# Joining two recurrences of a chunked triangular solve, from distance eight on, in a two-layer kernel

## The chip, the cores and the metric

The kernel runs on one core of a Trainium2 chip. The metric is the device time of one execution in microseconds, the median of several runs. The five engines of the core are called as the profile calls them: PE (TensorE; PEld is its weight load), DVE (VectorE), ACT (ScalarE), POOL (GpSimd) and SP (SyncE, which here only issues DMAs).

## The reference

The program is two transformer layers: an attention with a triangular solve, a routed mixture of experts, then a second layer of another kind. The change lies in the first attention alone. Its batch is 8, its length T = 512, with 16 heads of 8 channels:

```python
q, k, w = normalised projections of x            # (B, H, T, d); w is also convolved
C = jnp.einsum('bhtd,bhsd->bhts', w, w) * beta[:, :, None, :]
L = jnp.where(tri_s, C, 0.0) + jnp.eye(T)
Rhs = jnp.where(tri_s, jnp.einsum('bhtd,bhjd->bhtj', w, k), 0.0)
A = solve_triangular(L, Rhs, lower=True, unit_diagonal=True)
qw = jnp.where(tri, jnp.einsum('bhid,bhtd->bhit', q, w), 0.0)
S = jnp.einsum('bhid,bhjd->bhij', q, k) - jnp.einsum('bhit,bhtj->bhij', qw, beta[..., None] * A)
logits = S * scale + (G[..., :, None] - G[..., None, :])     # G: a running sum of log-gates
o = jnp.einsum('bhij,bhjd->bhid', softmax(masked logits), v)
```

The solve is a product of rank-one updates over the positions. The kernel cuts the 512 positions into 32 chunks of 16 (C = 16, NC = 32) and works them inside a chunk by distance d = 1 to 15, all chunks at once.

## The kernel before

A tile is 128 partitions (16 heads by 8 channels) by 512 positions. At distance d only the positions that have a partner at that distance within their chunk take part, n = 32 (16 - d) columns: 480 at d = 1, 256 at d = 8, 32 at d = 15. Three recurrences go through the same ring of four steps:

- a product on DVE of two tiles in SBUF: `tU` (weights by keys, L831) and `tX` (weights by `X2`, L837)
- a sum over the 8 channels of each head on PE, a product with the constant `block8` into PSUM, called pU (L1121, bank 0) and pX (L1129, banks 1 and 2)
- an eviction on DVE that multiplies the sum by weights: `yU` (L850) and `yX` (L855)
- an update on POOL that subtracts it: of the keys `K0` (L456, called uU) and of `X2` (L462, called uX)

`X2` holds two tiles of 512 columns: a = 0 the queries and a = 1 the weights. So there are three rings: U for the keys, X0 and X1. The product of distance d + 1 on a ring needs the update of distance d. After the products, DVE also makes `tS` (L819) of queries and keys, which PE gathers by distance (L1108).

The kernel goes through nine stages that are loops of their own on every engine. The first stage does only the front (projections, norms, the rings) of sequence 0. The next is the back (scores, softmax, values) of sequence 0 beside the front of sequence 1. Six iterations of a loop each do the back of sequence b, the front of sequence b + 1 and the routing of sequence b - 1 to the experts. A last stage does what is left. The experts and the second layer follow. The rings so run in eight fronts: one alone and seven woven with a back.

Within a stage each engine's order is fixed: `weave` steps the generators `front`, `back` and the routing in the order of a string per engine, one letter per `yield`. Engines wait for each other by semaphores only. PE's products of the routing share the rings' PSUM banks, and wait at fixed points of the rings (`gaps`, such as `e_yU(8)`, the eviction of U at distance 9, ahead of the count of experts, L1750).

A warm-up product (L207) fills PE in the first stage.

Of the kernel before, what the change touches and what calls it, by code (L numbers as in the profile page):

```python
# [15 lines left out]
C = 16  # L16
NC = T // C
# [210 lines left out]
def layer0_attention(nc, ps, xs, cst, wts, mods, dram, hrows, R):  # L228

    ctx = ExitStack()  # L230
    with ctx:
# [9 lines left out]
        def con(name):  # L241
            lo, hi = CONST[name]
            return cst[:, lo:hi]
# [4 lines left out]
        def chunks(ap):  # L248
            return ap.rearrange("p (c s) -> p c s", s=C)

        NB, LANES, DEPTH, NEAR = 128 // C, 3, 3, C // 2
        DISTANCES = [d for i in range(NEAR) for d in (i, NEAR + i)]
        stats, mv = sb("stats", [128, NT, 6]), sb("mv", [128, NT, 2])
        lnv, rstd = sb("lnv", [128, NT]), sb("rstd", [128, NT])
# [175 lines left out]
        def _(po):  # L430
# [8 lines left out]
            def front(over_back):  # L439
                po.wait_ge(*e_q())  # L440
                po.wait_ge(*e_k())
                nc.gpsimd.tensor_tensor(tS[:, 0, :], qf[:, :], K0[:, :], ALU.mult).then_inc(e_tS.sem, 1)
                yield
                po.wait_ge(*e_w())
                nc.gpsimd.tensor_copy(X2[:, 1, :], wf[:, :]).then_inc(e_uX0.sem, 1)
                yield
                po.wait_ge(*e_yX0())
                nc.gpsimd.tensor_tensor(X2[:, 0, :], qf[:, :], yX[:, 0, :], ALU.subtract).then_inc(e_uX0.sem, 1)
                for d in range(1, C):
                    n = NC * (C - d)  # L450
                    left, right = slice(0, C - d), slice(d, C)
                    yield
                    po.wait_ge(*e_yU(d - 1))
                    po.wait_ge(*e_tS(d - 1))
                    u = chunks(K0[:, :])[:, :, left]
                    nc.gpsimd.tensor_tensor(u, u, yU[:, 0:n].rearrange("p (c s) -> p c s", c=NC),  # L456
                                            ALU.subtract).then_inc(e_uU.sem, 1)
                    for a in range(2):
                        x = chunks(X2[:, a, :])[:, :, right]
                        yield  # L460
                        po.wait_ge(*e_yX(2 * d - 2 + a))
                        nc.gpsimd.tensor_tensor(x, x, yX[:, a, 0:n].rearrange("p (c s) -> p c s", c=NC),  # L462
                                                ALU.subtract).then_inc(e_uX.sem, 1)
# [234 lines left out]
        def _(ve):  # L698
# [18 lines left out]
            def front(tiles, over_back, routing=None):  # L717
# [104 lines left out]
                for d in range(1, C):  # L822
                    n = NC * (C - d)
                    left, right = slice(0, C - d), slice(d, C)
                    yield
                    if d == 1:
                        ve.wait_ge(*e_uX0())
                        ve.wait_ge(*e_k())
                    else:
                        ve.wait_ge(*e_uU(d - 2))  # L830
                    nc.vector.tensor_tensor(by_chunk(tU[:, 0:n]), chunks(wf[:, :])[:, :, right],  # L831
                                            chunks(K0[:, :])[:, :, left], ALU.mult).then_inc(e_tU.sem, 1)
                    for a in range(2):
                        yield
                        if d >= 2:
                            ve.wait_ge(*e_uX(2 * d - 4 + a))
                        nc.vector.tensor_tensor(by_chunk(tX[:, a, 0:n]), chunks(bw[:, :])[:, :, left], chunks(X2[:, a, :])[:, :, right],  # L837
                                                ALU.mult).then_inc(e_tX.sem, 1)
                    if d >= 2:
                        yield from products(d - 1)  # L840
                    if d == 9:
                        yield
                        ve.wait_ge(*e_pS(7))
                        ve.wait_ge(*e_gshift())
                        if over_back:
                            ve.wait_ge(*e_sdT())
                        nc.vector.tensor_tensor(Sd[:, 0, :], ps[:, 3, :], gshift[:, 0, :], ALU.subtract).then_inc(e_sd.sem, 1)
                    yield
                    ve.wait_ge(*e_pU(d - 1))
                    nc.vector.tensor_tensor(by_chunk(yU[:, 0:n]), chunks(bw[:, :])[:, :, right],  # L850
                                            by_chunk(ps[:, 0, 0:n]), ALU.mult).then_inc(e_yU.sem, 1)
                    for a in range(2):
                        yield
                        ve.wait_ge(*e_pX(2 * d - 2 + a))
                        nc.vector.tensor_tensor(by_chunk(yX[:, a, 0:n]), chunks(wf[:, :])[:, :, left],  # L855
                                                by_chunk(ps[:, 1 + a, 0:n]), ALU.mult).then_inc(e_yX.sem, 1)
# [191 lines left out]
        def _(pe):  # L1048
            mm = nc.tensor.matmul

            def front(over_back, routing=False):
# [61 lines left out]
                for d in range(1, C):  # L1113
# [5 lines left out]
                    if over_back and ("U", d) in held:  # L1119
                        pe.wait_ge(*held["U", d])  # L1120
                    mm(ps[:, 0, 0:n], con("block8"), tU[:, 0:n], start=True, stop=True).then_inc(e_pU.sem, 1)  # L1121
                    for a in range(2):
                        yield
                        pe.wait_ge(*e_tX(2 * d - 2 + a))
                        if d >= 2:
# [1627 lines left out]
```

## Time and profile before

| | us |
|---|---|
| median of 3 runs | 2341.49 (2337.08 to 2353.72) |
| the profiled execution | 2352.75 |
| its span, from the first to the last instruction | 2350.6 |
| the first stage's front, then the stage of sequences 0 and 1, begin at | 27.4, 145.3 |
| the six iterations begin at | 323.1, 514.3, 705.4, 896.5, 1087.6, 1278.8 |
| one iteration | 191.1 to 191.2 |
| PE busy over the span | 2062.1 (88%) |
| DVE busy over the span | 1640.6 (70%) |

Each engine runs its own queue in order, so a stretch is as long as the engine whose queue is full there, plus what that engine waits. The granted clock of PE is a share of full speed. Durations of products are from issue to the modelled end and overlap in the pipeline, so what a product costs PE is read from the distance of one start to the next.

### The profile page before, as it was taken

How to read it: one execution, taken by the hardware profiler on the slowest of the kernel's cores; microseconds unless marked ns; L12 is line 12 of the kernel's file. 1: busy time of each engine (PE TensorE's matmuls, PEld its weight loads, DVE VectorE, ACT ScalarE, POOL GpSimd, SP SyncE). 2: the span in 40 equal slices, each digit the busy share in tenths (PEclk: the TensorE clock that was granted, in tenths of full speed). 3: DMA queues.
4: the chain of work that ended last, by engine and by line, in shares of the span. 5: the costliest groups of instructions: out<-in, count | busy, mean ns of one | idle time of the engine just before them, and what ended most of it. 6: DMA issues, size and time to landing. Idle time of an engine off the chain costs nothing. (4 is left out here: it accounts for less than half of the span.)

```text
span 2350.6 us, 44343 instructions
## 1 busy us (share of the span) xinstructions
PE 2062.1 (88%) x16519; PEld 1376.3 (59%) x16519; DVE 1640.6 (70%) x3673; ACT 869.9 (37%) x1694; POOL 838.3 (36%) x871
## 2 busy tenths in 40 slices
PE   4798998988898898898898889989799999788885
PEld 2573563564555456456356455766799998345443
DVE  5868758838947947965884894541366765999996
ACT  2022232224123233123322412303166653887782
POOL 1523413632532441451263253140366653222221
PEclk7897998888898888888888889988899999899997
DMA  3000000000000000000000000030622223100000
GB/s 108 10 3 15 1 2 15 8 14 15 1 20 16 1 20 8 9 18 5 15 8 15 15 1 20 9 127 1 238 71 72 71 71 92 47 18 27 5 10 14
DMA packets 70189, 72.63 MB, mean 31 GB/s; under 512 B 12976, under 2 KB 58592, under 8 KB 69840
## 3 DMA queue, kind: packets, MB, share of 16 engines
q1 hardware_dynamic: 61296, 51.75, 7.3%
q0 software_dynamic: 8672, 17.91, 2.2%
q8 instruction: 142, 2.33, 0.4%
q14 instruction: 79, 0.65, 0.1%
HBM read 38.05 MB, written 27.43 MB: 28 GB/s over the span
## 5 line engine op out<-in xcount | busy, mean ns | idle before, releaser
L664 ACT ACTIVATE a_prep<-ps 128x1536 f32<-128x1536 f32 (+1 forms) x112 | 155.5, 1389 | 343.0 <-PE ps L1310 192.7
L905 DVE TENSOR_REDUCE a_mpart<-ps 128x4 f32<-128x512 f32 x320 | 199.5, 682 | 60.4 <-PE ps L1251 31.6
L1853 ACT ACTIVATE b_hid<-ps,b_stage 128x128 f32<-128x128 f32 x572 | 162.8, 368 | 144.4 <-PE ps L1968 127.2
L1838 POOL DMA_INDIRECT rows_y<-b_orow,b_target x143 | 164.7, 1152 | 123.7 <-DVE b_orow L1943 120.2
L456 POOL TENSOR_TENSOR a_K<-a_K,a_yU 128x480 f32<-128x480 f32 (+14 forms) x120 | 83.7, 697 | 341.2 <-DVE a_yU L850 339.9
L462 POOL TENSOR_TENSOR a_X<-a_X,a_txy 128x480 f32<-128x480 f32 (+14 forms) x240 | 181.5, 772 | 65.2 <-DVE a_txy L855 63.5
L1129 PE MATMUL ps<-a_txy,cst 128*128 128x480 f32 (+14 forms) x480 | 189.5, 502 | 11.8 <-DVE a_txy L837 11.0
L1977 PE MATMUL ps<-b_stage,b_hid 128*128 128x128 f32 x1144 | 151.4, 275 | 1.5 <-ACT b_hid L1853 1.5
L1968 PE MATMUL ps<-b_hTp,b_stage 128*128 128x128 f32 x1144 | 151.1, 275 | 0.0
L207 PE MATMUL ps<-cst 128*128 128x128 f32 x862 | 133.8, 303 | 15.6 <-issue 9.7
L1977 PEld LDWEIGHTS ps<-b_stage,b_hid 128*128 128x128 f32 x1144 | 139.2, 192 | 2.1 <-ACT b_hid L1853 2.1
L207 PEld LDWEIGHTS ps<-cst 128*128 128x128 f32 x862 | 119.8, 211 | 33.7 <-issue 30.5
L1968 PEld LDWEIGHTS ps<-b_hTp,b_stage 128*128 128x128 f32 x1144 | 139.0, 192 | 0.0
L872 DVE TENSOR_TENSOR a_mats<-ps,cst 128x512 f32<-128x512 f32 x112 | 69.9, 684 | 96.1 <-PE ps L1158 96.1
L1573 POOL DMA_INDIRECT rows_h<-a_mats,r_slot x112 | 111.1, 992 | 72.4 <-DVE a_mpart L905 47.8
L1129 PEld LDWEIGHTS ps<-a_txy,cst 128*128 128x128 f32 x480 | 88.0, 221 | 73.9 <-issue 46.9
L855 DVE TENSOR_TENSOR a_txy<-a_wf,ps 128x480 f32<-128x480 f32 (+14 forms) x240 | 94.5, 415 | 49.5 <-PE ps L1129 49.0
L837 DVE TENSOR_TENSOR a_txy<-a_bw,a_X 128x480 f32<-128x480 f32 (+14 forms) x240 | 110.9, 485 | 20.7 <-POOL a_X L462 20.5
L1121 PE MATMUL ps<-a_tU,cst 128*128 128x480 f32 (+14 forms) x240 | 96.7, 487 | 32.7 <-DVE a_tU L831 32.0
L1247 PE MATMUL ps<-a_aux_g,a_g_hotb 24*128 24x512 bf16 (+1 forms) x320 | 92.0, 414 | 28.2 <-DVE a_mpart L905 22.2
L1325 PE MATMUL ps<-a_prep,a_values 128*32 128x128 f32 x2560 | 113.7, 300 | 1.7 <-issue 1.7
L1906 DVE COPY b_stage<-b_w 128x1028 f32 x143 | 98.1, 686 | 10.6 <-issue 10.3
(467 smaller groups left out, 4546.4 us busy)
## 6 DMA issues: line engine op xcount, KB each, us to landing
b_hrow<-rows_h SPq DMA_DIRECT2D x143, 65.0 KB
b_w<-in_wexp SPq DMA_DIRECT2D x16, 514.0 KB
d_got<-rows_y SPq DMA_DIRECT2D x32, 256.0 KB, 3.8
rows_h<-a_txy SPq DMA_DIRECT2D x19, 325.0 KB
rows_y<-b_orow,b_target POOLq DMA_INDIRECT x143
out<-xs SPq DMA_DIRECT2D x8, 256.0 KB, 2.3
cst<-in_const SPq DMA_DIRECT2D x1, 1865.5 KB, 14.3
rows_h<-a_mats,r_slot POOLq DMA_INDIRECT x112
```

The costliest lines, as they stand in the source:

```text
L207: nc.tensor.matmul(out, square, square, start=True, stop=True, skip_group_check=True)
L462: nc.gpsimd.tensor_tensor(x, x, yX[:, a, 0:n].rearrange("p (c s) -> p c s", c=NC), ALU.subtract).then_inc(e_uX.sem, 1)
L664: nc.scalar.activation(Pt[:, at:at + width, :], ps[:, 4:4 + width, :], ACT.Exp).then_inc(e_exp.sem, width)
L837: nc.vector.tensor_tensor(by_chunk(tX[:, a, 0:n]), chunks(bw[:, :])[:, :, left], chunks(X2[:, a, :])[:, :, right], ALU.mult).then_inc(e_tX ...
L905: nc.vector.tensor_reduce(mpart[:, i, j, 4 * g:4 * g + 4], ps[:, 4 + n % 4, :].rearrange("p (r j) -> p r j", r=4), AX.X, ALU.max).then_inc ...
L1129: mm(ps[:, 1 + a, 0:n], con("block8"), tX[:, a, 0:n], start=True, stop=True).then_inc(e_pX.sem, 1)
L1325: last = mm(ps[32 * r:32 * r + 32, 7, 128 * g:128 * g + 128], vflat[:, v0:v0 + 32], Pt[:, at, 128 * r:128 * r + 128], start=j == i and g = ...
L1573: nc.gpsimd.indirect_dma_start(hrows, bass.IndirectOffsetOnAxis(R.slot[:, t, k:k + 1], 0), R.htok[:, t, k, :], None).then_inc(R.scattered, 16)
L1838: nc.gpsimd.indirect_dma_start(yrows, bass.IndirectOffsetOnAxis(target[:, p % DEEP:p % DEEP + 1], 0), orow[:, p % DEEP, :], None).then_inc ...
L1853: last = nc.scalar.activation(hid[:, p % 2, f, :], ps[:, p % 2, 128 * f:128 * f + 128], ACT.Gelu, bias=stage[:, p % 3, AT_B1 + f:AT_B1 + f ...
L1968: last = mm(ps[:, q % 2, 128 * f:128 * f + 128], stage[:, q % 3, 128 * f:128 * f + 128], hTp[:, q % 2, :], start=True, stop=True, skip_gro ...
L1977: last = mm(ps[:, 4 + r % 2, 0:D], hid[:, r % 2, f, :], stage[:, r % 3, F + D * f:F + D * f + D], start=f == 0, stop=f == NF - 1, skip_gro ...
```

## The change

For d of at least `JOINT = 8` the two rings X0 and X1 become one. `tX` of both is one DVE instruction over 2n columns, in which the factor `bw` is read twice by a step of zero. Their sum is one product of 2n columns, at most 512, into bank 1 alone. `yX` is one DVE instruction and the update of `X2` one POOL instruction. Each of the joined instructions stands where that of X1 stood (two `yield`s ahead of it), and adds 2 to its semaphore, so that all others find the counts that they know. Ring U, the distances below 8 and the strings of the order are as before.

```diff
+        JOINT = C // 2
@@ po (POOL)
+                    if d >= JOINT:
+                        yield
+                        yield
+                        po.wait_ge(*e_yX(2 * d - 1))
+                        x = X2[:, :, :].rearrange("p a (c s) -> p a c s", s=C)[:, :, :, right]
+                        nc.gpsimd.tensor_tensor(x, x, yX[:, :, 0:n].rearrange("p a (c s) -> p a c s", c=NC),
+                                                ALU.subtract).then_inc(e_uX.sem, 2)
+                        continue
@@ ve (DVE), product
+                    if d >= JOINT:
+                        yield
+                        yield
+                        ve.wait_ge(*e_uX(2 * d - 3))
+                        both_x = X2[:, :, :].rearrange("p a (c s) -> p a c s", s=C)[:, :, :, right]
+                        nc.vector.tensor_tensor(tX[:, :, 0:n].rearrange("p a (c s) -> p a c s", c=NC),
+                                                chunks(bw[:, :])[:, :, left].unsqueeze(1).broadcast_to([128, 2, NC, C - d]),
+                                                both_x, ALU.mult).then_inc(e_tX.sem, 2)
-                    for a in range(2):
+                    for a in range(2 if d < JOINT else 0):
@@ ve (DVE), eviction
+                    if d >= JOINT:
+                        yield
+                        yield
+                        ve.wait_ge(*e_pX(2 * d - 1))
+                        nc.vector.tensor_tensor(yX[:, :, 0:n].rearrange("p a (c s) -> p a c s", c=NC),
+                                                chunks(wf[:, :])[:, :, left].unsqueeze(1).broadcast_to([128, 2, NC, C - d]),
+                                                ps[:, 1, 0:2 * n].rearrange("p (a c s) -> p a c s", a=2, c=NC),
+                                                ALU.mult).then_inc(e_yX.sem, 2)
@@ pe (PE)
+                    if d >= JOINT:
+                        yield
+                        yield
+                        pe.wait_ge(*e_tX(2 * d - 1))
+                        pe.wait_ge(*e_yX(2 * d - 3))
+                        for a in range(2):
+                            if over_back and ("X", d, a) in held:
+                                pe.wait_ge(*held["X", d, a])
+                        mm(ps[:, 1, 0:2 * n].rearrange("p (a t) -> p a t", a=2), con("block8"), tX[:, :, 0:n], start=True,
+                           stop=True).then_inc(e_pX.sem, 2)
```

On PE, in the loop's iteration at distances 8 and 9, this stands in its queue before (L1129 is pX, L1121 pU, L1325 and L1301 products of the back, L1750 and L1751 the count of experts):

```order
555 L1129 MATMUL ps<-a_txy,cst 128x256 x2
556 L1108 MATMUL ps<-a_tS,cst 128x32x9
557 L1325 MATMUL ps<-a_prep,a_values 32x128 x8
558 L1121 MATMUL ps<-a_tU,cst 128x224
559 L1325 MATMUL ps<-a_prep,a_values 32x128 x4
560 L1129 MATMUL ps<-a_txy,cst 128x224
561 L1301 MATMUL ps<-a_aux_g,a_aux_l 128x512 x2
562 L1129 MATMUL ps<-a_txy,cst 128x224
563 L1750 MATMUL ps<-a_mats 128x64
```

The same place of the changed kernel, with its own line numbers (L1155 is the joined pX):

```order
540 L1155 MATMUL ps<-a_txy,cst 128x512
541 L1133 MATMUL ps<-a_tS,cst 128x32x9
542 L1360 MATMUL ps<-a_prep,a_values 32x128 x8
543 L1146 MATMUL ps<-a_tU,cst 128x224
544 L1360 MATMUL ps<-a_prep,a_values 32x128 x4
545 L1336 MATMUL ps<-a_aux_g,a_aux_l 128x512 x2
546 L1155 MATMUL ps<-a_txy,cst 128x448
547 L1785 MATMUL ps<-a_mats 128x64
```

The product of X0 ahead of the two products of the back is gone, and the joined one comes behind them.

On DVE, at the same distances, before (L837 is tX, L855 yX, L850 yU; the rows on `a_mats` are the routing):

```order
453 L855 TENSOR_TENSOR a_txy<-a_wf,ps 128x256
454 L1643 SCALAR_TENSOR_TENSOR a_mats<-a_mats 128x64
455 L855 TENSOR_TENSOR a_txy<-a_wf,ps 128x256
456 L1646 TENSOR_TENSOR a_mats<-a_mats 128x64
457 L831 TENSOR_TENSOR a_tU<-a_wf,a_K 128x224
458 L1649 TENSOR_TENSOR a_mats<-a_mats 128x64
459 L1653 TENSOR_REDUCE a_mats<-a_mats 128x4
460 L837 TENSOR_TENSOR a_txy<-a_bw,a_X 128x224
461 L1656 TENSOR_TENSOR a_mats<-a_mats 128x64
462 L837 TENSOR_TENSOR a_txy<-a_bw,a_X 128x224
```

And in the changed kernel (L873 is the joined yX, L847 the joined tX):

```order
453 L1678 SCALAR_TENSOR_TENSOR a_mats<-a_mats 128x64
454 L873 TENSOR_TENSOR a_txy<-a_wf,ps 128x2x256
455 L1681 TENSOR_TENSOR a_mats<-a_mats 128x64
456 L840 TENSOR_TENSOR a_tU<-a_wf,a_K 128x224
457 L1684 TENSOR_TENSOR a_mats<-a_mats 128x64
458 L1688 TENSOR_REDUCE a_mats<-a_mats 128x4
459 L1691 TENSOR_TENSOR a_mats<-a_mats 128x64
460 L847 TENSOR_TENSOR a_txy<-a_bw,a_X 128x2x224
```

The routing's step that stood between the two evictions now stands ahead of the joined one, and the joined tX behind what stood between the two.

## Rows read from the trace of the kernel before

**Rows 1.** The page: busy time by engine, and the group of products pX.

```profile
PE 2062.1 (88%) x16519; PEld 1376.3 (59%) x16519; DVE 1640.6 (70%) x3673; ACT 869.9 (37%) x1694; POOL 838.3 (36%) x871
...
L1129 PE MATMUL ps<-a_txy,cst 128*128 128x480 f32 (+14 forms) x480 | 189.5, 502 | 11.8 <-DVE a_txy L837 11.0
```

**Rows 2.** Stretches: one iteration, the sum of five, and six us of one.

```profile
323.10:514.30 191.20, 172.40 (x1528) 104.60 (x1528) 135.72 (x309) 55.93 (x84) 73.05 (x84) 0.87 0.04 11
...
sum 955.70, PE 859.27 PEld 522.52 DVE 676.84 ACT 279.71 POOL 364.67; mean PE 171.85 PEld 104.50 DVE 135.37 ACT 55.94 POOL 72.93
...
434.00:440.00 6.00, 5.22 (x50) 3.55 (x51) 4.74 (x16) 1.86 (x3) 2.06 (x3) 0.56 0.00 0
```

**Rows 3.** Timeline of PE in that iteration: start, us, then idle before.

```profile
434.78 1.22 PE L1121 MATMUL ps<-a_tU,cst 128*128 128x256 f32 x2 [1.04 <-DVE a_tU L831]
...
444.08 0.65 PE L1129 MATMUL ps<-a_txy,cst 128*128 128x224 f32 x2
444.86 0.44 PE L1750 MATMUL ps<-a_mats 128*128 128x64 f32 x2
...
461.20 0.61 PE L1129 MATMUL ps<-a_txy,cst 128*128 128x128 f32 x4
461.77 0.39 PE L1301 MATMUL ps<-a_aux_g,a_aux_l 32*128 32x512 bf16 x3
...
465.95 0.39 PE L1129 MATMUL ps<-a_txy,cst 128*128 128x96 f32 x2
466.26 0.39 PE L1301 MATMUL ps<-a_aux_g,a_aux_l 24*128 24x512 bf16 x3
...
467.80 0.46 PE L1129 MATMUL ps<-a_txy,cst 128*128 128x96 f32 x2
468.19 0.42 PE L1325 MATMUL ps<-a_prep,a_values 128*32 128x128 f32 x8
...
476.18 0.54 PE L1129 MATMUL ps<-a_txy,cst 128*128 128x32 f32 x4
477.81 0.39 PE L1301 MATMUL ps<-a_aux_g,a_aux_l 32*128 32x512 bf16 x3 [1.09 <-ACT a_prep L664]
```

**Rows 4.** Timeline of PE in the first stage: single products and their followers.

```profile
110.51 1.02 PE L1108 MATMUL ps<-a_tS,cst 128*128 128x512 f32 x2
111.37 0.61 PE L207 MATMUL ps<-cst 128*128 128x128 f32 x4
...
124.08 0.41 PE L1108 MATMUL ps<-a_tS,cst 128*128 128x64 f32 x2
124.33 0.66 PE L207 MATMUL ps<-cst 128*128 128x128 f32 x4
```

**Rows 5.** Groups by form to 1450 us: count, busy us, mean ns.

```profile
L855 DVE TENSOR_TENSOR a_txy<-a_wf,ps 128x480 f32<-128x480 f32 x16 | 10.5, 654 | 9.8 <-PE ps L1129 9.8
L855 DVE TENSOR_TENSOR a_txy<-a_wf,ps 128x256 f32<-128x256 f32 x16 | 6.7, 421 | 9.3 <-PE ps L1129 9.2
L462 POOL TENSOR_TENSOR a_X<-a_X,a_txy 128x480 f32<-128x480 f32 x16 | 20.3, 1274 | 2.8 <-DVE a_txy L855 2.7
L462 POOL TENSOR_TENSOR a_X<-a_X,a_txy 128x256 f32<-128x256 f32 x16 | 13.1, 823 | 6.8 <-DVE a_txy L855 6.0
L462 POOL TENSOR_TENSOR a_X<-a_X,a_txy 128x32 f32<-128x32 f32 x16 | 3.9, 264 | 0.0
```

**Rows 6.** Timeline of DVE and POOL at distances 8 and 9 of that iteration.

```profile
440.04 0.42 DVE L855 TENSOR_TENSOR a_txy<-a_wf,ps 128x256 f32<-128x256 f32 x1 [1.30 <-PE ps L1129]
440.89 0.42 DVE L855 TENSOR_TENSOR a_txy<-a_wf,ps 128x256 f32<-128x256 f32 x1 [0.23 <-PE ps L1129]
442.91 0.38 DVE L837 TENSOR_TENSOR a_txy<-a_bw,a_X 128x224 f32<-128x224 f32 x1
444.35 0.37 DVE L850 TENSOR_TENSOR a_yU<-a_bw,ps 128x224 f32<-128x224 f32 x1
...
440.54 1.80 POOL L462 TENSOR_TENSOR a_X<-a_X,a_txy 128x256 f32<-128x256 f32 x2 [1.00 <-DVE a_txy L855]
```

More of the change, by code:

```diff
@@ L851, in front @@
                                             by_chunk(ps[:, 0, 0:n]), ALU.mult).then_inc(e_yU.sem, 1)
-                    for a in range(2):
+                    if d >= JOINT:
[6 more added lines that the diff above has]
+                                                ALU.mult).then_inc(e_yX.sem, 2)
+                    for a in range(2 if d < JOINT else 0):
                         yield
@@ L1121, in front @@
                     mm(ps[:, 0, 0:n], con("block8"), tU[:, 0:n], start=True, stop=True).then_inc(e_pU.sem, 1)
-                    for a in range(2):
+                    if d >= JOINT:
[8 more added lines that the diff above has]
+                           stop=True).then_inc(e_pX.sem, 2)
+                    for a in range(2 if d < JOINT else 0):
                         yield
```

## The prediction

> **What bounds the kernel now.** I read the page first: PE is busy for 88% of the span and no other engine for more than 70% [rows 1]. Then the stretches. The changed code runs in the first stage, in the stage after it and in six iterations, so an iteration is the unit that counts. PE is busy for 172.4 of its 191.2 us and DVE for 135.7; five iterations together take 955.7 us, so they are alike to 0.1 us, and so is PE's granted clock, 0.87 [rows 2]. An edit in the loop therefore counts six times, or not at all.
>
> Next comes the timeline of PE in one iteration, where the reader is to see what PE does at distances 8 to 15 (434 to 478 us). Its products pX stand between products of the back, nearly without idle time. Over the whole kernel PE waits only 11.8 us ahead of pX [rows 1]. So PE's queue is the path here, and what counts is how long each entry holds it, from its start to the next one's. Two places differ. At 444.86 PE starts the count of experts [rows 3], which by the code waits for yU of distance 9; that runs on DVE from 444.35 for 0.37 us [rows 6], so it ends at 444.72, and the count follows within 0.14 us. There DVE is the path. At 477.81, behind the last pX, PE has waited 1.09 us for an exponential on ACT [rows 3]; what pX of distance 15 costs is hidden by that.
>
> **PE's share.** Each f32 product is two passes. Alone at full clock, a product of 512 columns holds PE for 111.37 - 110.51 = 0.86 us, and one of 64 columns for 124.33 - 124.08 = 0.25 us [rows 4]. At 0.86/512 = 1.68 ns a column, 0.25 us is 149 columns: I take 0.25 us below that and 1.68 ns a column above. Two products of 128 columns hold PE for 461.77 - 461.20 = 0.57 us [rows 3], so there is 0.07 us of entry besides 2 x 0.25. A product of 96 columns that stands by itself holds it for 0.31 and 0.39 us [rows 3], 0.06 to 0.14 us over 0.25: I take 0.1 us per entry. The gain at a distance is twice the time for n, less that for 2n, and 0.1 us where the two stood apart:
>
> - d = 8 (256 to 512), 0 us; d = 10 (192 to 384), 0 us
> - d = 9 (224 to 448), two entries become one, 0.1 us; d = 11 (160 to 320), the same, 0.1 us
> - d = 12 (128 to 256), 0.50 - 0.43 = 0.07 us
> - d = 13 (96 to 192), 0.50 - 0.32 = 0.18 us, with an entry 0.28 us
> - d = 14 and 15 (64 to 128, 32 to 64), 0.25 us each
>
> That is 1.05 us a front on PE's queue.
>
> **DVE and POOL.** yX takes 654 ns at 480 columns and 421 at 256, 1.04 ns a column [rows 5], so 512 columns take 0.69 us: the joined eviction ends 0.27 us later than the second one would if both start when the sum is complete. Joined updates gain: uX takes 1274 ns at 480 columns and 264 at 32, 2.25 ns a column, so 1.35 us for 512 against two of 0.82 [rows 5], 0.3 us less. On the engines' own busy time the change so only takes away. I cost that at nothing, since neither engine is the path where PE's queue is full.
>
> **What is lost: the stagger.** X0 went through its eviction and its update while X1 was still being summed. At distance 8 DVE evicts X0 at 440.04 and X1 at 440.89, and POOL works on both from 440.54 to 442.34 [rows 6]. The joined eviction can't start before 440.89 and ends at 441.58. The joined update then ends at about 442.95, 0.6 us later, although POOL has less to do. The joined tX of distance 9 (448 columns, 0.62 us) waits for that: about 443.0 to 443.6, where the second tX stood at 442.91 to 443.29 [rows 6]. On DVE's queue, tS, the shift and yU of distance 9 come behind it, and yU releases the count on PE. So the count starts 0.2 to 0.4 us later; I take 0.3 us. The joined pX of distance 9 stands in the place of the second one, at 444.08 [rows 3], behind two products of the back, so PE itself hardly waits for it. At distances 10 to 15 the old tX lay well ahead of pX, or waited for the pair on POOL, which now ends earlier: no new wait.
>
> An iteration so gains 1.05 us, less the 0.1 us of d = 9 (PE waits for DVE there) and the 0.25 us of d = 15 (hidden by the exponential), less 0.3 us: 0.4 us. Six give 2.4 us. In the stage before them, without routing, no count waits, so it keeps 1.05 us. In the first stage, front alone, the ring itself is the path: per distance 0.27 us of eviction against 0.3 us of update, both shrinking to a tenth at d = 15, so nothing within 1 us either way. The sum is 3.4 us. From the profiled 2352.75 us that leads to 2349.3; that execution lies 11.3 us over the median of 2341.49, which by the same step gives 2338.
>
> **The rivals.**
>
> *All of PE's gain arrives, and the granted clock follows.* For it: PE idles where the rings are late. At 434.78 pU has waited 1.04 us [rows 3], and in 434 to 440 the granted clock is 0.56, so mostly the lower level, 1.2 GHz [rows 2]. Seven fronts keep 1.05 us, 7.4 us: 2334. If each iteration lost such a stretch of lower clock, it would save 6 x 0.44 = 2.6 us, six times that 16 us: 2322 to 2326. Against it: that wait stands ahead of distance 8, and the change doesn't touch what causes it.
>
> *The stretch of lower clock grows.* The same price with the other sign, +16 us, 2354 to 2358. For it: the wait for yU of distance 9 grows by 0.3 us, in each of six like iterations. Against it: nothing in these rows says that 0.3 us more would bring it on.
>
> *Slower, as the rings turn from staggered to serial.* For a joined ring every step takes as long as the pair, and nothing runs beside it: at distance 8 eviction +0.27, product on DVE +0.27, sum +0.43 and update -0.3 us, 0.67 us a turn; at distance 12 about 0.3, at 15 none. Over eight distances that is some 2.6 us, in seven woven fronts 18 us, with the first stage 21: 2360 to 2362. It decides as soon as tX comes later than PE's arrival at pX at every distance, not at one; against it stand the 11.8 us of all such waits today over 240 products [rows 1]. The Trainium skill speaks for this rival (Perfetto Trace Analysis, Optimizing Scalar/DVE Operations): where those engines aren't saturated but leave bubbles on others, breaking instructions up may let work finish sooner, and the change does the reverse. By that rule the kernel gets slower; the trace agrees at distances 8 and 9 alone, where DVE is the path, and there with 0.3 us.
>
> **How the numbers follow.** The forecast, 2338 with its own range of 2330 to 2347 (the terms' bounds, and the runs shown, which lie up to 0.5% from their median), has 0.57. Full gain or less of the lower clock, 2322 to 2334, has 0.18; more of the lower clock, 2354 to 2358, 0.13; serial rings, 2360 to 2362 or a little beyond, 0.12. For 8 in 10 the range goes from 2324 to 2357. A measurement of this kernel tells about 1% from no change, 23 us: below 2318 or above 2365. Only the ends of the second and the last case reach there, with clock and scatter added: faster 0.09, slower 0.07, the same 0.84.
>
> **What would show it.** In the profile after: tX, yX and uX 64 times each as joined instructions, in place of 128; iterations of 190.5 to 191.2 us; the count of experts 0.2 to 0.4 us later behind pX of distance 8 than before; pX of d = 13 holding PE for about 0.4 us in place of 0.70; idle time ahead of the joined pX of at most 0.3 us at any distance. The prediction is wrong if PE idles ahead of the joined pX at distances 10 to 15, if the iterations' granted clock leaves 0.87 by more than 0.01, or if joined instructions take more than their columns' share.

## The result, and the profile after

The changed kernel takes 2371.93 us (median of ten runs, 2360.17 to 3178.25) against 2342.45 (ten runs, 2336.29 to 2353.72): a ratio of 1.0117 with a 95% interval of 1.0091 to 1.0144. It is slower by 1.2% where 2338 us and no measurable change were forecast; the time lies 15 us above the range. The single run of 3178 us is left out of the ratio. Run again beside other kernels it gave 1.0158 [1.0126, 1.019]. The profiled execution took 2361.87 us (span 2359.7), 10 us under its median, where that of before lay 11 us over its own, so the two traces show less than the medians do.

The page after, busy time by engine, answers to [rows 1].

```profile
span 2359.7 us, 44035 instructions
...
PE 2057.0 (87%) x16391; PEld 1357.6 (58%) x16391; DVE 1629.8 (69%) x3545; ACT 870.3 (37%) x1694; POOL 828.8 (35%) x807
```

DVE has 10.8 us less to do and POOL 9.5. PE makes 128 passes fewer, and its busy time is 5.1 us less; but that time goes with the granted clock, and in the traces of the two kernels run again it is 2036.2 us before and 2070.7 after. PE's time without work grew in both pairs, from 2350.6 - 2062.1 = 288.5 us to 302.7 here and from 296.5 to 308.0 there.

The stretches after, the first two iterations (length, busy time and count of PE, PEld, DVE, ACT, POOL, granted clock), answer to [rows 2].

```profile
325.30:519.10 193.80, 174.47 (x1512) 103.55 (x1512) 134.97 (x293) 55.87 (x84) 71.79 (x76) 0.86 0.04 11
519.10:707.50 188.40, 165.98 (x1512) 99.87 (x1512) 134.76 (x293) 55.85 (x84) 71.77 (x76) 0.91 0.04 12
```

The iterations are no longer alike. From the starts of their first transfers the six last 193.8, 188.3, 193.9, 194.5, 194.6 and 191.5 us, 1156.6 in all against 1146.4. The one at a clock of 0.91 is shorter than any of before in its trace; the others are longer. A second trace of before, further down, shows that its iterations aren't always alike either: there they last 187.1 to 192.0 us.

PE's timeline of the first iteration answers to [rows 3]. The iteration begins at 325.3 and that of before at 323.1, so 2.2 us are to be taken off.

```profile
437.03 1.22 PE L1146 MATMUL ps<-a_tU,cst 128*128 128x256 f32 x2 [1.05 <-DVE a_tU L840]
...
444.54 0.65 PE L1146 MATMUL ps<-a_tU,cst 128*128 128x224 f32 x2
...
446.44 0.99 PE L1155 MATMUL ps<-a_txy,cst 128*128 128x448 f32 x2 [0.57 <-issue]
447.91 0.44 PE L1785 MATMUL ps<-a_mats 128*128 128x64 f32 x2 [0.48 <-DVE a_yU L867]
...
465.53 0.60 PE L1155 MATMUL ps<-a_txy,cst 128*128 128x256 f32 x2
466.10 0.39 PE L1336 MATMUL ps<-a_aux_g,a_aux_l 32*128 32x512 bf16 x3
...
472.11 0.59 PE L1155 MATMUL ps<-a_txy,cst 128*128 128x192 f32 x2
472.63 0.43 PE L1360 MATMUL ps<-a_prep,a_values 128*32 128x128 f32 x8
...
481.13 0.39 PE L1336 MATMUL ps<-a_aux_g,a_aux_l 32*128 32x512 bf16 x3 [0.99 <-ACT a_prep L673]
```

Ahead of the joined pX of distance 9 PE idles 0.57 us, and ahead of the count of experts (L1785) another 0.48 us, until DVE has evicted yU of that distance. The count starts at 447.91 - 2.2 = 445.71, 0.85 us later than at 444.86. The DVE and POOL rows of the same place, which answer to [rows 6], show how it comes about.

```profile
443.21 0.69 DVE L873 TENSOR_TENSOR a_txy<-a_wf,ps 128x512 f32<-128x512 f32 x1 [2.09 <-PE ps L1155]
443.82 0.22 DVE L1681 TENSOR_TENSOR a_mats<-a_mats 128x64 f32<-128x64 f32 x1
443.95 0.39 DVE L840 TENSOR_TENSOR a_tU<-a_wf,a_K 128x224 f32<-128x224 f32 x1
444.25 1.28 DVE L1684 TENSOR_TENSOR a_mats<-a_mats 128x64 f32<-128x64 f32 x1
445.46 0.21 DVE L1688 TENSOR_REDUCE a_mats<-a_mats 128x4 f32<-128x64 f32 x1
445.59 0.21 DVE L1691 TENSOR_TENSOR a_mats<-a_mats 128x64 f32<-128x64 f32 x1
445.72 0.61 DVE L847 TENSOR_TENSOR a_txy<-a_bw,a_X 128x448 f32<-128x448 f32 x1
...
446.79 0.68 DVE L864 TENSOR_TENSOR a_Sd<-ps,a_gshift 128x512 f32<-128x512 f32 x1
447.39 0.37 DVE L867 TENSOR_TENSOR a_yU<-a_bw,ps 128x224 f32<-128x224 f32 x1
```

```profile
444.05 1.41 POOL L464 TENSOR_TENSOR a_X<-a_X,a_txy 128x512 f32<-128x512 f32 x1 [2.32 <-DVE a_txy L873]
```

The reader is to follow DVE's queue from top to bottom. The joined eviction (L873) releases POOL's update, which ends at 444.05 + 1.41 = 445.46. The small routing step L1684 holds DVE for 1.28 us, up to the same moment, though its like L1681 takes 0.22. In the kernel before the same step, there L1649, was held for 0.75 us, up to the end of POOL's two shorter updates at 442.34:

```profile
441.67 0.75 DVE L1649 TENSOR_TENSOR a_mats<-a_mats 128x64 f32<-128x64 f32 x1
```

Back in the changed kernel, two more small steps come behind the held one, then the joined tX of distance 9 (L847), which holds DVE for 0.61 us where the second single one held it for 0.38, then the subtraction for the decay (L864, 0.68 us), and only then yU (L867), for which the count waits.

PE's waits over the six iterations (us in total, times, longest), after:

```profile
PE ps L1155 <- issue: 5.0, 8, 0.8
...
PE ps L1785 <- DVE a_yU L867: 2.9, 6, 0.5
```

In the same stretch of before the count waited for yU 3 times:

```profile
PE ps L1750 <- DVE a_yU L850: 0.5, 3, 0.2
```

So the wait is at the count in each of the six iterations. The third place is the first front, which runs without the back's products. PE there after, distances 8, 9, 14 and 15:

```profile
103.63 0.70 PE L1146 MATMUL ps<-a_tU,cst 128*128 128x256 f32 x2
105.09 1.10 PE L1155 MATMUL ps<-a_txy,cst 128*128 128x512 f32 x2 [0.32 <-issue]
...
109.23 0.99 PE L1155 MATMUL ps<-a_txy,cst 128*128 128x448 f32 x2 [0.80 <-issue]
...
124.68 0.46 PE L1155 MATMUL ps<-a_txy,cst 128*128 128x128 f32 x2 [0.58 <-issue]
125.87 0.31 PE L1146 MATMUL ps<-a_tU,cst 128*128 128x32 f32 x2
```

And before, pU of distances 8 and 15:

```profile
104.49 0.70 PE L1121 MATMUL ps<-a_tU,cst 128*128 128x256 f32 x2
...
123.49 0.31 PE L1121 MATMUL ps<-a_tU,cst 128*128 128x32 f32 x2
```

From pU of distance 8 to that of 15 it takes 125.87 - 103.63 = 22.2 us, before 19.0: 3.2 us more, with a wait of 0.3 to 0.8 us ahead of each joined pX but that of distance 13. The whole stage takes 121.8 us, before 118.0.

### The profile page after: what moved, and what is told of

Same layout as the page of the kernel before. It is cut to its first block and busy times, and to the rows that moved or that the text cites. A ratio compares the mean times of both kernels' runs of the same rounds, so it can differ in the third digit from the quotient of the medians.

```text
span 2359.7 us, 44035 instructions
## 1 busy us (share of the span) xinstructions
PE 2057.0 (87%) x16391; PEld 1357.6 (58%) x16391; DVE 1629.8 (69%) x3545; ACT 870.3 (37%) x1694; POOL 828.8 (35%) x807
## 5 line engine op out<-in xcount | busy, mean ns | idle before, releaser
L930 DVE TENSOR_REDUCE a_mpart<-ps 128x4 f32<-128x512 f32 x320 | 199.4, 682 | 58.8 <-PE ps L1286 35.3
L207 PE MATMUL ps<-cst 128*128 128x128 f32 x862 | 132.6, 302 | 14.3 <-issue 9.7
L471 POOL TENSOR_TENSOR a_X<-a_X,a_txy 128x480 f32<-128x480 f32 (+6 forms) x112 | 117.7, 1066 | 49.8 <-DVE a_txy L880 49.8
L1164 PE MATMUL ps<-a_txy,cst 128*128 128x480 f32 (+6 forms) x224 | 119.2, 635 | 11.8 <-DVE a_txy L854 11.1
L1941 DVE COPY b_stage<-b_w 128x1028 f32 x143 | 98.0, 686 | 10.8 <-issue 10.5
L1360 PEld LDWEIGHTS ps<-a_prep,a_values 128*32 128x32 f32 x2560 | 67.3, 117 | 60.5 <-issue 51.7
L1345 PEld LDWEIGHTS ps<-a_shared,a_roll_k 32*16 32x16 f32 (+6 forms) x1792 | 72.0, 145 | 45.1 <-issue 36.6
L1978 DVE TENSOR_SCALAR b_orow<-ps,b_hrow 128x128 f32<-128x128 f32 x143 | 50.1, 350 | 67.0 <-PE ps L2012 45.6
```

Source lines behind the costliest of these rows:

```text
L207: nc.tensor.matmul(out, square, square, start=True, stop=True, skip_group_check=True)
L930: nc.vector.tensor_reduce(mpart[:, i, j, 4 * g:4 * g + 4], ps[:, 4 + n % 4, :].rearrange("p (r j) -> p r j", r=4), AX.X, ALU.max).then_inc ...
L1164: mm(ps[:, 1 + a, 0:n], con("block8"), tX[:, a, 0:n], start=True, stop=True).then_inc(e_pX.sem, 1)
L1360: last = mm(ps[32 * r:32 * r + 32, 7, 128 * g:128 * g + 128], vflat[:, v0:v0 + 32], Pt[:, at, 128 * r:128 * r + 128], start=j == i and g = ...
L1941: nc.vector.tensor_copy(stage[:, p % 3, :], we[:, bass.ds(owners.pop(), 1), :]).then_inc(e_stage.sem, 1)
```

## The experiments

Theory A: the loss comes from distance 8, where the joined ring brings distance 9 late and PE waits. Theory B: every joined distance costs, since its ring is serial. Theory C: any change of PE's order moves the granted clock, here for the worse. Ratios are against runs of the kernel before on the same chip, with 95% intervals.

**Which distances.** The set of joined distances is made a parameter. The product, the sum, the eviction and the update use it alike; the other four kernels of this group differ in the first line alone.

```diff
-        JOINT = C // 2
+        JOINED = range(10, C)
...
-                    if d >= JOINT:
+                    if d in JOINED:
...
-                    for a in range(2 if d < JOINT else 0):
+                    for a in range(0 if d in JOINED else 2):
```

e1, from distance 10 on. 

> Joins the rings from distance 10 on, distances 8 and 9 stay apart as before. Theory A (the loss arises at distances 8 and 9 of the six iterations, where the count of experts on PE waits for DVE, and in the lower clock that follows): no loss, 0.996 to 1.001 of before, the count as early as before, iterations of 190 to 191.2 us. Theory B (every joined distance costs, as the ring is serial): of the joined columns distances 10 to 15 hold 21 of 36, so a good half of the 27 us stays, about 1.006. Theory C (any change of the loop's length shifts the granted clock for the worse): about 1.01.


Measured: 1.0012 [0.9982, 1.0042].

e2, 8 and 9 alone.

```diff
+        JOINED = (8, 9)
```

> Joins the rings at distances 8 and 9 alone. Theory A: the whole loss and a little more, since the savings on PE at 13 to 15 are gone: 1.011 to 1.016, the count 0.8 us later than before. Theory B: under half of the loss, about 1.005. Theory C: about 1.01.


Measured: 1.0085 [1.0053, 1.0117], nearer to A than to B, but below what A said.

e4, from 12 on.

```diff
+        JOINED = range(12, C)
```

> Joins the rings from distance 12 on, where the products have at most 256 columns. Theory A: 0.996 to 1.000, about 0.6 us saved in each iteration on PE. Theory B: 10 of 36 joined columns, about 1.003. Theory C: about 1.01.


Measured: 1.0013 [0.9983, 1.0043].

e6, from 9 on.

```diff
+        JOINED = range(9, C)
```

> Joins the rings from distance 9 on and leaves the count where it was. Theory A: the update of X2 at distance 8 ends as early as before, the joined tX of distance 9 at most 0.2 us later, so the count 0.1 to 0.2 us later: 0.999 to 1.003. Theory B: about 1.008, as in the run with the count in bank 2.


Measured: 1.0007 [0.9981, 1.0034].

e7, distance 8 alone.

```diff
+        JOINED = (8,)
```

> Joins the rings at distance 8 alone. Theory A: this is the place of the loss: 1.005 to 1.010, the count 0.5 to 0.8 us later. Theory B: 8 of 36 columns, about 1.002.


Measured: 1.0114 [1.0081, 1.0146], as much as the whole change and a little more than A said. Joining distances 9 to 15 costs nothing that can be measured, though it changes PE's order at seven of the eight distances: B and C fall as causes of this loss. Even with distance 9 single again, PE waits there. The timeline of PE in the second iteration of e7 (it begins at 519.9):

```profile
639.73 0.65 PE L1164 MATMUL ps<-a_txy,cst 128*128 128x224 f32 x2 [0.29 <-DVE a_txy L854]
...
641.69 0.44 PE L1785 MATMUL ps<-a_mats 128*128 128x64 f32 x2 [0.42 <-DVE a_yU L867]
```

That iteration lasts 198.1 us. Two stretches of it:

```profile
651.00:662.00 11.00, 11.00 (x168) 7.14 (x169) 6.95 (x23) 3.34 (x3) 7.68 (x12) 1.00 0.08 24
662.00:692.00 30.00, 30.00 (x245) 17.70 (x238) 5.50 (x23) 7.75 (x7) 14.89 (x22) 0.50 0.09 29
```

The same place of the kernel before, as far into its iteration:

```profile
656.40:686.40 30.00, 28.65 (x340) 17.31 (x329) 6.83 (x26) 11.88 (x11) 14.72 (x22) 0.83 0.09 29
```

The granted clock is full while PE is busy without a gap, and then falls to 0.50, 1.2 GHz, for 30 us. No wait stands in front of that fall; the waits of distance 9 lie 20 us earlier. That the waits bring this fall on is not shown.

**The count.** e3 keeps the whole change and moves the count of experts from bank 0 to bank 2, which the joined rings don't use. There it waits for an earlier eviction, that of X1 at distance 7, and PE doesn't stop for yU of distance 9. The other lines that move the count and its reader to bank 2 are left out here.

```diff
-            gaps = {"xT": e_yU(2), "back": e_yX(6), "log": e_yX(9), "count": e_yU(8), "turn": e_yX(16), "bias": e_yX(19)}
+            gaps = {"xT": e_yU(2), "back": e_yX(6), "log": e_yX(9), "count": e_yX(13), "turn": e_yX(16), "bias": e_yX(19)}
...
-    mm(ps[:, 0, 0:E * NT], R.const("ones"), by_expert, start=True, stop=True, skip_group_check=True)
+    mm(ps[:, 2, 0:E * NT], R.const("ones"), by_expert, start=True, stop=True, skip_group_check=True)
...
+    pe.wait_ge(*V.counted())
```

> All eight distances joined, but the count of experts goes to PSUM bank 2, which the joined rings no longer use, and so doesn't wait for yU of distance 9. Theory A: most of the loss goes, 0.998 to 1.004; PE still waits about 0.6 us for the joined tX of distance 9. Theory B: the loss stays, 1.010 to 1.012. Theory C: can be either.


Measured: 1.0038 [1.0012, 1.0064]. Two thirds of the loss are gone with every joined instruction in place. The wait ahead of the joined pX of distance 9 is still there, 0.3 to 0.6 us in each of the six iterations.

e5 is the same with distances from 9 on.

```diff
+        JOINED = range(9, C)
...
+            gaps = {"xT": e_yU(2), "back": e_yX(6), "log": e_yX(9), "count": e_yX(15), "turn": e_yX(16), "bias": e_yX(19)}
```

> Joins the rings from distance 9 on, so that X0 and X1 of distance 8 stay staggered, and the count of experts goes to PSUM bank 2, free from distance 9 on. Theory A (the loss is the lost stagger at distance 8, through tX and yU of distance 9, to the count on PE): neither wait is left, and PE keeps what the joins save: 0.995 to 0.999, the count about 0.5 us earlier than before after pU of distance 9. Theory B (each joined distance costs): seven eighths of the distances, 28 of 36 columns, about 1.008.


Measured: 0.9997 [0.997, 1.0025]. It is the best version with joined distances, and not measurably better than the kernel before: what PE was expected to keep, 0.1 to 0.5%, doesn't show.

**PE kept busy.** e8 gives PE four small products around the joined pX of distance 9, whose results nobody uses.

```diff
+                        if routing and d == 9:
+                            for _ in range(2):
+                                mm(ps[:, 2, 0:128], con("ident"), con("ident"), start=True, stop=True, skip_group_check=True)
                         mm(ps[:, 1, 0:2 * n].rearrange("p (a t) -> p a t", a=2), con("block8"), tX[:, :, 0:n], start=True,
                            stop=True).then_inc(e_pX.sem, 2)
+                        if routing and d == 9:
+                            for _ in range(2):
+                                mm(ps[:, 2, 0:128], con("ident"), con("ident"), start=True, stop=True, skip_group_check=True)
```

> The changed kernel, and in the six iterations PE makes two products of 128 columns into the unused bank 2 ahead of the joined pX of distance 9 and two behind it, 0.5 us each pair, where it otherwise waits 0.57 and 0.48 us. The result isn't used. If the loss beyond the waits themselves comes from the granted clock that falls after them, the kernel gets faster than the changed one, 1.004 to 1.009 of before, with less time at the lower clock in 447 to 458 us of an iteration's kind. If the clock has no part in it, the time stays or grows by 1 to 3 us, 1.011 to 1.013.


Measured: 1.0095 [1.0064, 1.0127], which overlaps the changed kernel's, so the time decides nothing. The trace tells more. PE at distance 9 of its first iteration (begins at 332.4; L1152 and L1162 are the added products):

```profile
448.99 0.65 PE L1146 MATMUL ps<-a_tU,cst 128*128 128x224 f32 x2
...
450.25 0.71 PE L1152 MATMUL ps<-cst 128*128 128x128 f32 x4
450.79 0.92 PE L1158 MATMUL ps<-a_txy,cst 128*128 128x448 f32 x2
451.55 0.61 PE L1162 MATMUL ps<-cst 128*128 128x128 f32 x4
452.14 0.44 PE L1791 MATMUL ps<-a_mats 128*128 128x64 f32 x2
```

Neither wait of distance 9 is left, in any of the six iterations. Five of the six last 194 us or more all the same, and they hold 301 us at the lower clock together (added up from the granted clock of short stretches, as all such sums below), no less than the changed kernel's 280 and 289. So PE's idle time at distance 9 isn't needed for the lower clock. The count is still late: 452.14 - 448.99 = 3.15 us behind pU of distance 9, against 447.91 - 444.54 = 3.37 in the changed kernel and 444.86 - 442.25 = 2.61 before.

**Which step at distance 8.** s1 joins the update of POOL alone there; the product on DVE, the sum and the eviction are two each, as in the kernel before.

```diff
+        JOINED = (8,)
...
-                    if d >= JOINT:
+                    if d in JOINED:
                         yield
                         yield
                         po.wait_ge(*e_yX(2 * d - 1))
...
-                    if d >= JOINT:
+                    if d in ():
                         yield
                         yield
                         ve.wait_ge(*e_uX(2 * d - 3))
```

> At distance 8 only the update of X2 on POOL is joined; products, sums and evictions stay apart, and so do all other distances. If the lost stagger of sum and eviction makes the loss, little of it is here: the joined update starts after the second eviction and ends 0.3 to 0.5 us later than the pair did, the count 0.2 to 0.4 us later, 1.000 to 1.005. If the one long hold of POOL, behind which DVE's small steps stand still, makes it: 1.007 to 1.011, as with distance 8 joined whole.


Measured: 1.0061 [1.0039, 1.0084], between the two forecasts. PE waits at the count here too, 2.3 us in the six iterations, and none of them is as long as 194 us. s3 joins the product on DVE and the sum alone; eviction and update stay two. Of its edit only the eviction's lines, which find the sum of X1 behind that of X0 in bank 1, are shown.

```diff
-                        ve.wait_ge(*e_pX(2 * d - 2 + a))
+                        ve.wait_ge(*e_pX(2 * d - 1 if d in JOINED else 2 * d - 2 + a))
...
-                                                by_chunk(ps[:, 1 + a, 0:n]), ALU.mult).then_inc(e_yX.sem, 1)
+                                                by_chunk(ps[:, 1, a * n:a * n + n] if d in JOINED else ps[:, 1 + a, 0:n]),
+                                                ALU.mult).then_inc(e_yX.sem, 1)
```

> At distance 8 the products on DVE and the sum on PE are joined; evictions and updates stay apart, and so do all other distances. If the lost stagger of the sum makes the loss: the first eviction starts where the second did, the pair of updates ends 0.5 to 0.8 us later than before, the count 0.5 to 0.8 us later, 1.006 to 1.011. If POOL's long hold makes it: 1.000 to 1.004.


Measured: 1.0124 [1.0086, 1.0163]. Its profiled execution, 2344.8 us, was its fastest, and a second profile shows a slower one.

> The kernel in which at distance 8 only the product and the sum are joined, profiled again. If the late sum costs through later work of distance 9, an execution near its median (2367 us) shows the count 0.4 us or more later than in the kernel before (over 3.0 us from the product of U of distance 9 to the count) or iterations of 194 us and more with over 50 us at the lower clock. If the count stands as before (2.5 to 2.7 us) and the iterations are long all the same, the loss is in the clock without a wait at the count.


Measured: 2380.89 us, with iterations of 198.7 and 200.5 us. The count is not late behind pU of distance 9 (2.52 us); the wait now stands ahead of that pU, as PE in its second iteration shows, with the DVE step that it waits for:

```profile
638.18 0.65 PE L1147 MATMUL ps<-a_tU,cst 128*128 128x224 f32 x2 [0.69 <-DVE a_tU L840]
...
640.70 0.44 PE L1786 MATMUL ps<-a_mats 128*128 128x64 f32 x2
```

```profile
637.20 0.92 DVE L840 TENSOR_TENSOR a_tU<-a_wf,a_K 128x224 f32<-128x224 f32 x1
```

That step, tU of distance 9, took 0.39 us in the changed kernel; here it stands beside POOL's two updates of X2 (636.47 to 637.87). What was expected of the count did not come; the long iterations did. So as much can be lost without a wait at the count. s4 is the counterpart: the whole change, but at distance 8 the update is two instructions again.

```diff
+        JOINED = range(8, C)
...
-                    if d >= JOINT:
+                    if d in JOINED and d > 8:
                         yield
                         yield
                         po.wait_ge(*e_yX(2 * d - 1))
```

> The changed kernel, except that at distance 8 alone GpSimd's update is again two instructions (product, sum and eviction there stay one, and distances 9 to 15 are as changed). If the long update is what makes distance 9 late: VectorE's 64-column steps between the update and the joined product of distance 9 take 0.2 us each and none over 1 us, the joined product of distance 9 starts 0.3 to 0.6 us earlier than in the changed kernel (120.4 us into the iteration), the count at 122.0 to 122.3 us instead of 122.6, and the ratio is 1.002 to 1.007. If the joined sum and eviction cost as much by themselves, the ratio stays at 1.009 to 1.014, as with the sum alone.


Measured: 1.0111 [1.006, 1.0162], nothing gained. DVE at distance 9 of s4's first iteration (begins at 329.3):

```profile
444.65 0.74 DVE L1684 TENSOR_TENSOR a_mats<-a_mats 128x64 f32<-128x64 f32 x1
445.32 0.21 DVE L1688 TENSOR_REDUCE a_mats<-a_mats 128x4 f32<-128x64 f32 x1
445.45 0.63 DVE L1691 TENSOR_TENSOR a_mats<-a_mats 128x64 f32<-128x64 f32 x1
446.09 0.63 DVE L847 TENSOR_TENSOR a_txy<-a_bw,a_X 128x448 f32<-128x448 f32 x1
...
447.17 0.69 DVE L864 TENSOR_TENSOR a_Sd<-ps,a_gshift 128x512 f32<-128x512 f32 x1
447.77 0.38 DVE L867 TENSOR_TENSOR a_yU<-a_bw,ps 128x224 f32<-128x224 f32 x1
```

The two short updates hold two routing steps (0.74 and 0.63 us) where the long one held one for 1.28, tX starts no sooner, and the count waits 0.48 us as in the changed kernel. The long update is not what makes the loss; the joined product and sum, behind which no eviction starts before both sums are done, are enough (s3), and the joined update alone costs half (s1). The parts don't add up.

**DVE's queue at distance 9.** s5 is the changed kernel with the decay's subtraction moved behind yU.

```diff
-                    if d == 9:
-                        yield
-                        ve.wait_ge(*e_pS(7))
-                        ve.wait_ge(*e_gshift())
-                        if over_back:
-                            ve.wait_ge(*e_sdT())
-                        nc.vector.tensor_tensor(Sd[:, 0, :], ps[:, 3, :], gshift[:, 0, :], ALU.subtract).then_inc(e_sd.sem, 1)
                     yield
                     ve.wait_ge(*e_pU(d - 1))
                     nc.vector.tensor_tensor(by_chunk(yU[:, 0:n]), chunks(bw[:, :])[:, :, right],
                                             by_chunk(ps[:, 0, 0:n]), ALU.mult).then_inc(e_yU.sem, 1)
+                    if d == 9:
+                        yield
+                        ve.wait_ge(*e_pS(7))
+                        ve.wait_ge(*e_gshift())
+                        if over_back:
+                            ve.wait_ge(*e_sdT())
+                        nc.vector.tensor_tensor(Sd[:, 0, :], ps[:, 3, :], gshift[:, 0, :], ALU.subtract).then_inc(e_sd.sem, 1)
```

> The changed kernel, except that at distance 9 VectorE's subtraction for the decay (0.68 us) stands behind the eviction of U, which the count waits for, and not ahead of it. If the count is late since VectorE's queue brings that eviction late: the count comes 0.4 to 0.6 us earlier, at 122.0 to 122.2 us into the iteration, its wait for yU is gone, and the ratio is 1.004 to 1.008 (the wait of the joined product of distance 9, 0.57 us, stays). If the wait ahead of the joined product is what costs, or the swap only moves the wait to the decay's product of distance 8, which waits for the subtraction, the ratio stays at 1.010 to 1.014.


Measured: 1.0041 [1.001, 1.0072]. PE at distance 9 of its first iteration (begins at 324.1):

```profile
445.14 0.99 PE L1155 MATMUL ps<-a_txy,cst 128*128 128x448 f32 x2 [0.55 <-issue]
446.02 0.44 PE L1785 MATMUL ps<-a_mats 128*128 128x64 f32 x2
```

And DVE there:

```profile
442.95 1.29 DVE L1684 TENSOR_TENSOR a_mats<-a_mats 128x64 f32<-128x64 f32 x1
...
445.49 0.38 DVE L860 TENSOR_TENSOR a_yU<-a_bw,ps 128x224 f32<-128x224 f32 x1
445.79 0.68 DVE L868 TENSOR_TENSOR a_Sd<-ps,a_gshift 128x512 f32<-128x512 f32 x1
```

The blocked routing step and the wait ahead of pX are still there, the wait at the count is gone, and so is most of the loss. s7 makes the same swap in the kernel before, with the same diff.

> Control of the run before: the kernel before with the same two VectorE steps swapped at distance 9. Its count waits only 0.15 us for the eviction of U, so both theories expect at most 0.15 us per iteration, which is 0.998 to 1.002. If it gains more than 0.3% by itself, what the swap gives the changed kernel says nothing on the change.


Measured: 1.0 [0.9967, 1.0033]. The swap pays only where the joined ring has made yU late.

**The two kernels again**, unchanged. The changed one:

> The changed kernel once more, beside the others on one chip, for its time and a second trace: 1.008 to 1.015. If the granted clock makes the part of the loss that the waits don't explain, some of its iterations are 197 us and longer and hold 60 us and more at the lower clock, as three of six were with distance 8 joined alone.


Measured: 1.0158 [1.0126, 1.019]. One of its iterations is of that kind, 199.4 us with 62 us at the lower clock. And the one before, one execution:

> The kernel before once more, for a second trace: iterations of 185 to 192 us, none with 60 us at the lower clock. Iterations of 197 us here too would say that the low clock isn't the change's doing.


Measured: 2334.9 us, span 2332.7, iterations of 187.1 to 192.0 us with at most 45 us at the lower clock.

**All traces side by side.** Lengths from the start of each iteration's first transfer to the next one's; six iterations in each trace.

| kernel | sum of six, us | iterations of 194 us or more |
|---|---|---|
| before; again | 1146.4; 1132.8 | 0; 0 |
| after; again | 1156.6; 1163.1 | 2; 4 |
| e2 (8, 9); e7 (8) | 1168.5; 1165.1 | 3; 3 |
| e8; s4 | 1167.2; 1158.2 | 5; 3 |
| s3; its second profile | 1140.4; 1164.9 | 0; 3 |
| e1; e4; e6 | 1138.4; 1135.9; 1140.2 | 0; 0; 1 |
| e3; s5 (whole change, no stop at the count) | 1140.3; 1146.1 | 0; 0 |
| e5; s1; s7 | 1134.0; 1149.4; 1136.9 | 0; 0; 0 |

Where the sum of distance 8 is joined and neither the count nor the subtraction was moved, 23 of 48 iterations are that long; elsewhere 1 of 60. The bound of 194 us was chosen with the traces at hand; two more iterations of after last 193.8 and 193.9. The two traces of after have on average 1159.9 us in the six, those of before 1139.6: 20 us of the 27 to 37 that the medians and the second ratio give (2342.45 x 0.0117 = 27, 2339.28 x 0.0158 = 37). The first stage adds 4 (121.8 and 122.1 us, before 118.0 and 117.9). The rest lies within what the stages before and behind the iterations differ by from trace to trace.

## Why the prediction was wrong

**Right: what the change removes.** Joined instructions are 64 in place of 128, and DVE and POOL are less busy. From pU of distance 12 to that of 15 an iteration of after takes 14.3 us at full clock (465.21 to 479.48), before 14.9 to 15.3; the forecast 0.07 + 0.28 + 0.25 us is about that. The sizes within it were off: the joined pX of distance 12 holds PE for 466.10 - 465.53 = 0.57 us, exactly as the pair did, where 0.43 were forecast, and that of distance 13 for 472.63 - 472.11 = 0.52 in place of 0.4. The stage before the iterations went from 177.8 to 176.8 us in this pair of traces, as forecast, but from 176.8 to 180.3 in the other, so that shows nothing. The pX of distance 15 is hidden by the exponential, which PE waits 0.99 us for, as said.

**Wrong: "What is lost: the stagger", at its end.** The chain was the right one, but its last term, 0.3 us for the count, measured 0.85. In time of before (2.2 us off), the eviction starts at 441.01 (forecast 440.89). POOL begins 0.15 us behind its end, for which the forecast had nothing, and takes 1.41 us (1.35), so the update ends at 443.26 (442.95). The joined tX then starts at 443.52, where 443.0 was forecast (443.6 was to be its end): 0.26 us of the half are DVE's own queue, two routing steps that come behind a third one, held until POOL was done. The prediction passed over these steps. So tX starts 0.6 us later than the second tX of before (442.91) and takes 0.2 us longer, and what it had named behind tX, tS, the shift and yU, hands on the whole of that to the count. And "PE itself hardly waits for it" failed: PE waits 0.57 us ahead of pX (0.4 to 0.7 us in the six iterations) and 0.48 us ahead of the count. That s5 takes the second wait away, and most of the loss with it, while the same swap gives the kernel before nothing (s7), shows that in the changed kernel the late count is the step that mattered.

A page of the Trainium skill bears on the held step: by SBUF — State Buffer, Who interferes with whom, a VectorE instruction with two inputs in SBUF contends with a GpSimd instruction that reads SBUF, and the order of issue decides which of the two is blocked. The trace agrees: 1.28 us against 0.22, ending with POOL's update that had begun 0.2 us ahead of it, and two holds of 0.74 and 0.63 us beside two updates in s4. But s4 shows as well that this alone is not the loss.

**Wrong in part: nothing hangs on the clock.** The rival "the stretch of lower clock grows", with a chance of 0.13 and a price of 16 us, had a share in it; its reason against, that nothing in the rows says that 0.3 us more would bring it on, was no reason. The two waits are 1.05 us an iteration, some 6 us in six, and the six iterations lost 20. Part of that is the clock: the longest iterations take 198 to 201 us, with 61 to 66 us at the lower clock in e2, e7 and the second profile of s3, against 47 to 48 in before's first trace and 34 to 45 in its second. But it is not the whole. The six iterations hold 288 and 227 us at the lower clock in the two traces of before, and 280 and 289 in those of after: in the first pair the time grows by 10 us while the lower clock takes less of it. On average it is 27 us more. In before an iteration with 34 us at the lower clock takes 187.5 us and one with 48 us 191.1, which is 0.26 us for each; by that estimate 27 us of it make 7 of the 20. The executions agree. Those with a mean granted clock of 0.900 to 0.904 take 2350.7 us on average in before (13 of them) and 2365.0 in after (6): 14 us lie between them at the same clock. The forecast of 190.5 to 191.2 us, all alike, failed too; but before's second trace doesn't keep to it either, so the prediction had taken what one execution showed for a property of the kernel.

**Wrong by 3 us: the first front.** The joined rings were said to cost nothing within 1 us there; they cost 3.2, as the serial rival had it (21 less 18 us). There PE waits ahead of seven of the eight joined pX. The rule of the Trainium skill that the prediction named beside this rival, of breaking instructions up, is borne out in that stage. In the woven iterations that rival fell: e6 joins seven distances for 1.0007.

**Open.** Why an iteration turns long in one case and not in the next is not settled: with PE's idle time of distance 9 filled (e8) five of six are long, with a wait at the count in each (s1) none is, and in e7 the clock fell behind 11 us without idle time. Where the part of the 20 us that is neither the two waits nor the clock goes is not shown. Nor is it settled why the update alone costs half and the sum alone all. Of the last 0.4% in e3 and s5, 9 us, the first front explains 3, and the wait ahead of pX of distance 9, some 0.5 us in each of the six iterations of both, may explain 3 more; no run takes that wait away alone.

## What to carry to other kernels

Before two staggered chains are joined, follow the queue of the engine that serves both, at the first joined step, down to the instruction that the bound engine waits for, with every small step that stands between; the joined pair may be cheaper on each engine and still come late there. If it does, reorder that queue first, or begin the join one step later: here the one took most of the loss away, and the other all that can be measured of it. What a late instruction on the bound engine costs is not the length of its waits: 6 us of waits came with 20 us in the iterations, filling one engine's idle time with other work (e8) gave nothing clear back, and bringing the late instruction forward (s5) gave back two thirds. And one trace's granted clock is not the kernel's: before's own iterations were all alike in one execution and 187 to 192 us in the next.

## What the runs showed of the hardware

In e7 TensorE's granted clock went from 1.00 to 0.50 for 30 us in a stretch in which it was busy for 30.00 of 30.00 us, behind 11.00 busy of 11.00, so the low level is not found only where the engine idles just before. A 64-column VectorE step took 1.28 us in place of 0.22 beside one GpSimd update of 512 columns (after), and one of 224 columns 0.92 in place of 0.39 beside two of 256 (s3's second profile). And a product of 256 columns, joined from two of 128, held TensorE for 0.57 us in the loop, no less than the two had (after and before).
